# Expert blocks of a mixture of experts: gate and up products with features on partitions, weights transferred for every block

**Profiler page.** The page is one execution under the profiler, slowest core; times in us unless marked ns, Lnnn a source line. Parts: engine busy times, 40 slices in busy tenths (PEclk is TensorE's granted clock), DMA queues, the critical chain, the costliest instruction groups (busy, mean ns, idle before and its releaser), DMA issues.

```text
span 890.2 us, 15454 instructions
## 1 busy us (share of the span) xinstructions
PE 735.9 (83%) x5063; PEld 355.2 (40%) x5063; DVE 569.9 (64%) x961; ACT 506.8 (57%) x1064; POOL 254.3 (29%) x395
## 2 busy tenths in 40 slices
PE   1884499999878998889987888589899999999970
PEld 0441022223233232332232322365566666666650
DVE  5588789998878988688977770262344444444434
ACT  3573178878876878767878678521233333333320
POOL 2585010111113611117111062124033333334330
PEclk9997599999999999999999999888999999999995
DMA  6135102222012211112111013012011111111109
GB/s 191 41 131 182 45 2 63 64 62 60 25 45 72 68 57 45 55 28 82 41 38 41 2 38 108 1 31 57 10 42 42 41 43 43 42 43 42 39 13 282
DMA packets 55737, 52.51 MB, mean 59 GB/s; under 512 B 8477, under 2 KB 47704, under 8 KB 55660
## 3 DMA queue, kind: packets, MB, share of 16 engines
q1 hardware_dynamic: 50460, 41.78, 16.4%
q0 software_dynamic: 4320, 8.47, 2.9%
q10 hardware_dynamic: 880, 1.28, 0.4%
HBM read 33.26 MB, written 18.75 MB: 58 GB/s over the span
## 4 chain that ended last, share of the span: by engine, by line
PE 61%; DVE 17%; ACT 10%; DMA 4%; SPq 4%; issue 3%; POOL 0%; ACTq 0%; DVEq 0%; POOLq 0%
PE ps L1262 12%; DVE mx L942 12%; PE ps L1325 7%; PE ps L1339 7%; PE ps L1340 7%; PE ps L1248 7%; ACT arena L731 5%; PE ps L1144 4%; PE ps L1317 3%; PE ps L1222 3%; SPq L469 2%; PE ps L1156 2%; DMA k_scr<-arena 2%; PE ps L1231 1%; SPq L557 1%
## 5 line engine op out<-in xcount | busy, mean ns | idle before, releaser
L942 DVE TENSOR_REDUCE mx<-ps 128x2 f32<-128x1024 f32 (+3 forms) x352 | 341.9, 1024 | 52.3 <-PE ps L1144 51.7
L731 ACT ACTIVATE arena<-ps 128x512 f32<-128x512 f32 x576 | 299.6, 604 | 39.2 <-PE ps L1248 36.5
L1248 PE MATMUL ps<-arena 51*128 51x512 bf16 (+4 forms) x768 | 183.5, 335 | 33.1 <-ACT arena L731 25.6
L1144 PE MATMUL ps<-arena 48*128 48x512 bf16 (+4 forms) x768 | 174.1, 349 | 37.9 <-DVE mx L942 32.7
L1262 PE MATMUL ps<-arena,v_all 128*9 128x512 f32 (+3 forms) x1536 | 157.8, 499 | 9.8 <-ACT arena L731 9.7
L655 POOL DMA_INDIRECT y_scr<-v_all,idx_u x71 | 69.7, 981 | 162.5 <-ACT v_all L831 156.2
L1248 PEld LDWEIGHTS ps<-arena 63*128 63x128 bf16 (+1 forms) x768 | 53.3, 95 | 153.2 <-ACT arena L731 102.3
L1075 DVE TENSOR_TENSOR v_all<-v_all,ps 128x512 f32<-128x512 f32 x71 | 48.9, 689 | 81.2 <-PE ps L1340 81.2
L600 POOL CAST m_part<-m_neg 16x128 bf16<-16x128 f32 x32 | 9.0, 282 | 306.0 <-ACT m_neg L746 306.0
L838 ACT ACTIVATE v_all<-ps 128x512 f32<-128x512 f32 x71 | 42.4, 597 | 67.2 <-PE ps L1339 67.2
L1070 DVE COPY v_all<-ps 128x512 f32<-128x512 f32 x71 | 49.1, 691 | 48.3 <-PE ps L1317 48.3
(11 more groups left out here) (157 smaller groups left out, 761.8 us busy)
## 6 DMA issues: line engine op xcount, KB each, us to landing
v_all<-x_scr SPq DMA_DIRECT2D x71, 65.0 KB, 1.8
arena<-y_scr SPq DMA_DIRECT2D x16, 256.0 KB, 5.2
q_scr<-arena SPq DMA_DIRECT2D x8, 384.0 KB, 3.1
k_scr<-arena SPq DMA_DIRECT2D x8, 384.0 KB, 4.3
arena<-q_scr SPq DMA_DIRECT2D x32, 96.0 KB
arena<-k_scr SPq DMA_DIRECT2D x32, 96.0 KB
x_all<-in_L_attn_x_dram SPq DMA_DIRECT2D x4, 512.0 KB, 7.5
arena<-q_scr SPq DMA_DIRECT2D x32, 64.0 KB
```

The costliest lines, as they stand in the source:

```text
L731: act.activation(prob[:, rr % 3, j:j + len(prs), 0:w], ps[4 + n % 3][:, 0:len(prs) * w].rearrange("p (j t) -> p j t", t=w), ACT.Exp, scale ...
L942: ins = dve.tensor_reduce(dst[:, :, r:r + n_r, qt % TC], two[:, :, at:at + n_r * w].rearrange("p h (a w) -> p h a w", w=w), AX.X, ALU.max)
L1144: ins = pe.matmul(banks[:, 2 * (n % 2) + h, at:at + w], q_op[i % 3][HALF_ROWS * h:HALF_ROWS * h + rows, r, qt * P:qt * P + P], k_op[i % 3] ...
L1248: ins = pe.matmul(ps[4 + n % 3][:, a * w + at:a * w + at + sw], k_op[i % 3][HALF_ROWS * h:HALF_ROWS * h + rows, pr, kt * P:kt * P + P], q_ ...
```

**Timings so far.**

| | before |
|---|---|
| time, median of 3 (us) | 891.2 |
| time of the profiled execution (us) | 892.04 |
| its span (us) | 890.2 |
| its mean granted TensorE clock | 0.944 |
| TensorE matmul busy | 735.9 us, 83% |
| TensorE weight load busy | 355.2 us, 40% |
| VectorE busy | 569.9 us, 64% |
| ScalarE busy | 506.8 us, 57% |
| GpSimd busy | 254.3 us, 29% |
| transfers | 52.51 MB, mean 59 GB/s |

**Task.**

```python
x = x + attention(layernorm(x))
xt = layernorm(x).reshape(-1, 128)
scores = softmax(xt @ gate_w.T)
topk_w, topk_i = top_k(scores, 2)
combine = (one_hot(topk_i, 8) * topk_w[..., None]).sum(axis=1)
g = einsum('nd,edf->enf', xt, gate_k)      # gate_k: (8, 128, 512)
u = einsum('nd,edf->enf', xt, up_k)        # up_k:   (8, 128, 512)
a = silu(g) * u
eo = einsum('enf,efd->end', a, down_k)     # down_k: (8, 512, 128)
y = einsum('end,ne->nd', eo, combine)
shared = silu(xt @ sh_gate) * (xt @ sh_up) @ sh_down
x = x + (y + shared).reshape(4, 1024, 128)
```

**Change tried.** Gate and up products swap their operands: the weights are now the stationary tile (four tiles of 128 hidden features each) and the turned tokens the moving one, so that the hidden features come out on partitions. The activations then have the form that the down product reads, and the four turns, their copy and one stage of TensorE's order are gone; down now writes two banks in turn. A stationary tile is not addressed by a register here: gate and up weights are first copied side by side to an HBM scratch, and SyncE transfers the 512 KB of a block's expert into one of four SBUF buffers, from an address that a register gives. The down weights stay in SBUF and are loaded earlier.

```diff
-        wg_sb = view(NE * F, (NE, F), start=0, of=w_arena)
-        wu_sb = view(NE * F, (NE, F), of=w_arena)
-        wd_sb = view(NE * F, (NE, F // P, E), of=w_arena)
+        wd_sb = view(NE * F, (NE, F // P, E), start=0, of=w_arena)
+        wb = view(WB * 2 * F, (WB, 2, F), of=w_arena)
+        rows_at = at[0]
+        at[0] += NE * F
...
             def expert_weights(e):
                 if e == 0:
                     sp.wait_ge(s_vr, NCH)
-                sp.dma_start(wg_sb[:, e], gate_k[e]).then_inc(s_ew, 16)
-                sp.dma_start(wu_sb[:, e], up_k[e]).then_inc(s_ew, 16)
+                sp.dma_start(w_scr[e * P:e * P + P, 0], gate_k[e]).then_inc(s_ws, 16)
+                sp.dma_start(w_scr[e * P:e * P + P, 1], up_k[e]).then_inc(s_ws, 16)
+                sp.dma_start(wd_sb[:, e], down_k[e].rearrange("(c p) d -> p c d", p=P)).then_inc(s_ew, 16)
...
-            sp.wait_ge(s_xs, 16 * TOP * TB * (B - 1))
-            for e in range(NE):
-                sp.dma_start(wd_sb[:, e], down_k[e].rearrange("(c p) d -> p c d", p=P)).then_inc(s_ew, 16)
-
             sp.wait_ge(s_tr, 1)
             for e in range(NE):
                 row = sp.value_load(tail_row[0:1, e:e + 1], min_val=0, max_val=UNUSED - P)
                 sp.dma_start(x_scr[bass.ds(row, P), :], zero_sb[:]).then_inc(s_tc, 16)
+            def block_weights(m):
+                if m >= WB:
+                    sp.wait_ge(s_bu, m - WB + 1)
+                row = sp.value_load(b_w[0:1, m:m + 1], min_val=0, max_val=(NE - 1) * P)
+                sp.dma_start(wb[:, m % WB], w_scr[bass.ds(row, P)]).then_inc(s_wl[m % WB], 16)
+
             sp.wait_ge(s_be, 1)
+            sp.wait_ge(s_ws, 16 * 2 * NE)
+            for m in range(WB):
+                block_weights(m)
...
                     sp.wait_ge(s_bi, m - XB + 1)
                 row = sp.value_load(b_row[0:1, m:m + 1], min_val=0, max_val=X_ROWS - P)
                 sp.dma_start(xb[:, m % XB], x_scr[bass.ds(row, P), :]).then_inc(s_bl[m % XB], 16)
+                if m >= XB - WB and m + WB - (XB - WB) < NBLK:
+                    block_weights(m + WB - (XB - WB))
...
                 dve.tensor_scalar(b_exp[:], b_exp_f[:], float(NE - 1), None, ALU.min)
+                chain(dve.tensor_scalar(b_low[:], b_exp_f[:], float(NE - 1), None, ALU.min))
+                dve.tensor_scalar(b_w[:], b_low[:], float(P), None, ALU.mult)
...
-                act.activation(yb[:, m % 2], ps[7][:, 0:E], ACT.Copy, scale=xb[:, m % XB, E + 1:E + 2]).then_inc(s_by, 1)
+                act.activation(yb[:, m % 2], ps[5 + m % 2][:, 0:E], ACT.Copy, scale=xb[:, m % XB, E + 1:E + 2]).then_inc(s_by, 1)
...
-                if m >= 2:
-                    block_y(m - 2)
-            block_y(NBLK - 2)
+                if m >= 1:
+                    block_y(m - 1)
             block_y(NBLK - 1)
...
-            def block_act_t(m):
-                dve.wait_ge(s_bp, m + 1)
-                dve.tensor_copy(b_act_t[:, m % 2], ps[5 + m % 2]).then_inc(s_bc, 1)
-
             for m in range(NBLK):
                 dve.wait_ge(s_bs, m + 1)
                 dve.wait_ge(s_bu, m + 1)
+                if m >= 2:
+                    dve.wait_ge(s_bd, m - 1)
                 dve.tensor_tensor(b_act[:, m % 2], b_silu[:, m % 2], ps[3 + m % 2], ALU.mult).then_inc(s_ba, 1)
-                if m >= 1:
-                    block_act_t(m - 1)
-            block_act_t(NBLK - 1)
...
-            def block_act_turn(m):
+            def block_down(m, e):
                 pe.wait_ge(s_ba, m + 1)
+                if m >= 2:
+                    pe.wait_ge(s_by, m - 1)
                 for c in range(F // P):
-                    ins = pe.transpose(ps[5 + m % 2][:, c * P:c * P + P], b_act[:, m % 2, c * P:c * P + P], ident[:])
-                ins.then_inc(s_bp, 1)
-
-            def block_down(m, e):
-                pe.wait_ge(s_bc, m + 1)
-                if m >= 1:
-                    pe.wait_ge(s_by, m)
-                for c in range(F // P):
-                    ins = pe.matmul(ps[7][:, 0:E], b_act_t[:, m % 2, c * P:c * P + P], wd_sb[:, e, c],
+                    ins = pe.matmul(ps[5 + m % 2][:, 0:E], b_act[:, m % 2, c * P:c * P + P], wd_sb[:, e, c],
                                     start=(c == 0), stop=(c == F // P - 1))
                 ins.then_inc(s_bd, 1)
 
             pe.wait_ge(s_sa, NCH)
             pe.wait_ge(s_be, 1)
-            pe.wait_ge(s_ew, 16 * (3 * NE + 3))
             block_turn(0)
             experts = [expert(0)]
             for m in range(NBLK):
-                e = experts[m]
                 pe.wait_ge(s_bt, m + 1)
                 if m >= 2:
                     pe.wait_ge(s_ba, m - 1)
-                pe.matmul(ps[1 + m % 2], xb_t[:, m % 2], wg_sb[:, e], start=True, stop=True).then_inc(s_bg, 1)
-                pe.matmul(ps[3 + m % 2], xb_t[:, m % 2], wu_sb[:, e], start=True, stop=True).then_inc(s_bu, 1)
+                pe.wait_ge(s_wl[m % WB], 16 * (m // WB + 1))
+                for w, bank, done in ((0, 1 + m % 2, s_bg), (1, 3 + m % 2, s_bu)):
+                    for c in range(F // P):
+                        ins = pe.matmul(ps[bank][:, c * P:c * P + P], wb[:, m % WB, w, c * P:c * P + P], xb_t[:, m % 2],
+                                        start=True, stop=True)
+                    ins.then_inc(done, 1)
                 if m + 1 < NBLK:
                     block_turn(m + 1)
                     experts.append(expert(m + 1))
-                if m >= 2:
-                    block_down(m - 2, experts[m - 2])
                 if m >= 1:
-                    block_act_turn(m - 1)
-            block_down(NBLK - 2, experts[NBLK - 2])
-            block_act_turn(NBLK - 1)
+                    block_down(m - 1, experts[m - 1])
             block_down(NBLK - 1, experts[NBLK - 1])
```

More of the change, by code:

```diff
@@ L40 @@
 XB = 8
+WB = 4
 NOWHERE = 1.0e6
@@ L194, in build @@
     y_scr = nc.dram_tensor("y_scr", (TOP * B * T, E), F32).ap()
+    w_scr = nc.dram_tensor("w_scr", (NE * P, 2, F), F32).ap()
     m_scr = nc.dram_tensor("m_scr", (NG, 2, 3, HG * W), BF16).ap()
@@ L269, in build @@
         parts = [view(2 * 3 * W // 2, (2, 3, W), BF16, start=prob_at + i * 3 * W) for i in range(4)]
-        rows = view(TOP * TB * ROW, (TOP * TB, ROW), start=2 * NE * F, of=w_arena)
+        rows = view(TOP * TB * ROW, (TOP * TB, ROW), start=rows_at, of=w_arena)
         rows = [rows, rows, rows, view(TOP * TB * ROW, (TOP * TB, ROW), start=0)]
@@ L281, in build @@
         b_act = view(2 * F, (2, F), of=spare)
-        b_act_t = view(2 * F, (2, F), of=spare)
         yb = view(2 * E, (2, E), of=spare)
@@ L327, in build @@
         b_exp = sb("b_exp", [1, NBLK], I32)
+        b_low = sb("b_low", [1, NBLK])
+        b_w = sb("b_w", [1, NBLK], I32)
         idx_u = sb("idx_u", [P, 4], U32)
@@ L341, in build @@
         s_ew = sem("expert_weights_loaded")
+        s_ws = sem("gate_and_up_side_by_side")
+        s_wl = [sem(f"block_weights_loaded{i}") for i in range(WB)]
         s_vone = sem("v_ones_set")
@@ L408, in build @@
         s_ba = sem("block_act")
-        s_bp = sem("block_act_turned")
-        s_bc = sem("block_act_t_ready")
         s_bd = sem("block_down")
@@ L1219, in shared_hidden @@
                     elif s == 0:
-                        pe.wait_ge(s_ew, 16 * (2 * NE + 3))
+                        pe.wait_ge(s_ew, 16 * (NE + 3))
                     for w, bank in ((sg_sb, 0), (su_sb, 2)):
```

**Forecast.** The prediction took TensorE's own work to bound the expert blocks. From 891 us it took 27 for the blocks and 1.5 for the stage's end and added 1 for the copies: 863.5 us, range 856 to 880.

**Effect.** Run time went down by 2.8%.

The change takes the kernel from 891.38 to 865.86 us (medians of four runs each); the ratio is 0.9722, with a 95% interval of 0.9679 to 0.9764. The kernel before ran from 888.92 to 894.13 us, the changed one from 862.45 to 869.67. The profiled execution of the changed kernel was the longest of its four.

A forecast was written before the change was run, and what follows sets the result against it.

The forecast's parts named there:

- TensorE's own work sets the pace of the expert blocks: Expert blocks: TensorE is busy throughout; without the turns a block takes 2.78 us instead of 3.16, 27 us over 71 blocks.
- a turn and a copy that the last blocks no longer wait for: End of the block stage: its last dependent chain loses a turn and a copy, about 1.5 us.
- The price of the new form: Expert blocks: gate and up, four products each in the down product's form, cost 0.89 us each, as down does.
- The transfers are hidden: Expert blocks: weights take 1.92 us a block at 273 GB/s, with other traffic 2.4 of 2.78 us, so they fit.
- The forecast's strongest rival: Expert blocks: transfers reach only 191 GB/s, 3.4 us a block, TensorE waits, about 908 us; slower overall had chance 0.11.
- One microsecond for the copies under attention: Attention: the extra copies between HBM regions run under it, with 1 us allowed for them.

**Why the prediction was right.**

The kernel before took 891.38 us and the changed one 865.86, where 863.5 was forecast with 856 to 880 as the range.

**Main cause: TensorE's own work sets the pace of the expert blocks, and the change takes the turns of the activations out of it.** A block went from 3.16 to 2.79 us (forecast: 2.78) and the stage of 71 blocks from 228.26 to 200.09 us, 28.2 less (forecast: 27, and 1.5 for a turn and a copy that the last blocks no longer wait for). Of these, 71 x 0.37 = 26.3 us are the blocks, and the other 1.9 the stage's two ends; TensorE's waits for VectorE's copy there, 1.7 us in the kernel before, are gone. With the turns and their copy alone left out, and gate and up in their old form, a block took 2.73 us and the stage 195.02: 33.2 us less than before, and the kernel took 862.1 us. So removing the turns, with their copy and their place in TensorE's order, is worth 33.2 us. Of these the new form of gate and up costs 4.7, and the weight transfers 0.4: without the transfers after the first four blocks the stage of the changed kernel took 199.71 us.

That the time came within 2.4 us of the forecast is in part luck: four executions of the changed kernel lie between 862.45 and 869.67 us, for a reason that the forecast did not have (below). The stage, 28.2 us against 28.5, is the better test.

**The price of the new form, read from the down product, was right.** Each of gate and up was priced at the 0.89 us of the down product, which already had the form that they would get; together they take 1.78 where they took 1.72. They do the same arithmetic with weight tiles that change every 128 columns, and that costs about 0.03 us a product.
**The transfers are hidden, as forecast; their price was too high.** The forecast was that a block's transfers take 2.4 of its 2.78 us, at the 273 GB/s that the end of the kernel moved. Without the transfers after the first four blocks the stage took 199.71 us instead of 200.09, so they cost 0.4 us. With every block's weights transferred twice the engines moved 353 GB/s; at that rate the 0.65 MB of a block are 1.84 us (an estimate), not 2.4. The forecast's strongest rival, that only 191 GB/s would be reached and the time be 908 us, did not come true: 232 were asked for and delivered.

**One microsecond for the copies under attention was not found.** The forecast allowed 1 us for copying gate and up side by side in HBM while attention runs. In the profiled executions attention ended 5.9 us later in the changed kernel than before (VectorE's last reciprocal, which normalises the last attention output, starts at 567.23 against 561.37 us), but the copies are not what does it: with only the turns out and no copies it ended at 569.07, with all the copies but no block transfers at 559.96, and with each block's weights taken straight from the inputs, without copies, at 559.61. The lateness goes with the clock that TensorE was granted. Between 240 and 300 us it was a mix of 2.4 and 1.2 GHz that is 0.86 of full speed in the two late executions and 0.97 in the early ones and in the kernel before; 3.7 of the 5.9 us had arisen by 293 us, and more came where the clock fell again (0.83 from 550 to 560 us, where the kernel before had 1.00). The times of one kernel go with it too: the changed kernel took 862.45 and 862.77 us at a mean granted clock of 0.941, 868.94 at 0.938 and 869.67, the profiled execution, at 0.931. So the profiled pair shows 22.4 us (892.04 to 869.67) where the stage gained 28.2. In the changed kernel it fell to 0.71 from 280 to 290 us, after ten microseconds in which TensorE was busy 8.35 at clock 1.00; the kernel before was busy 8.63 of the same ten and kept 1.00. What makes the clock fall in one execution and not in the next is open.

**What to carry to other kernels.**

When a product is to be given another form, look for a product in the same trace that already has it: the down product priced gate and up to within 0.01 us each. A transposition between two products can be had for little by making the first product deliver the form that the second reads, even at the price of streaming weights, as long as the stage is bound by TensorE and the transfers land ahead. Then watch two things. The small transfers share the engines with the large ones: with the weights doubled, it was their landing times, and the buffers that wait for them, that held the blocks up, while no wait for weights was recorded. And the queue that issues the transfers has a time per block of its own, to be held against the block's.

**What was not expected of the hardware.**

- The busy share of the transfer engines is no linear measure of what is left. The stage moved 232 GB/s at a share of 0.79 and, with the weights doubled, 353 GB/s at 0.98. The Trainium skill ("DMA: Bandwidth & Descriptors", Specifications) gives about 358 GB/s as the limit of the HBM for one core; the run's 353, at a share of 0.98, comes close to it, but one slice of 22.5 us moved 378, so that it is no strict limit here.
- Large transfers slow down small ones well before the engines are full, here at a share of 0.79. A scatter of one block's output took 2.3 us to land beside 42 GB/s, 4.1 beside 232 and 5.4 beside 353. In the changed kernel ScalarE already waited 33.9 us for such scatters, and the stage lost 0.4 us by it, at one block; with the weights doubled it waited 90.2 us, its order held back the turned tokens behind them, and the block grew to 3.34 us without a recorded wait for weights. Whether more than two output buffers would have kept the pace was not tried, and at a share of 0.98 it is not shown that the engines themselves had the room.
- The same 512 KB in two transfers from two tensors, instead of one transfer from the copy that holds them side by side, cost 5.5 us of stage (205.61 against 200.09) at a share of 0.74. The trace shows SyncE's queue behind it: with three transfers to issue for a block instead of two it took 2.93 us a block, more than TensorE's 2.79, and waited 2.1 us in all for free buffers where the changed kernel's SyncE waited 41.3. No run tested this by issuing them from another engine.
